# A two-layer decoder on eight cores: cross scores on 32-row parts, small denominators by query, a divided first load, and work moved between engines

### What does this kernel compute?

```python
x = x + mixer(_layernorm(x), ...)                 # L0 attn  ("m")
x = x + xattn0(_layernorm(x), ctx_1024, ...)      # L0 xattn ("x0")
x = x + moe(_layernorm(x), ...)                   # L0 ffn   ("s0", then 8 experts, 2 used)
x = x + attn1(_layernorm(x), ...)                 # L1 attn  ("s1")
x = x + xattn1(_layernorm(x), ctx_1024, ...)      # L1 xattn ("x1")
x = x + mlp(_layernorm(x), ...)                   # L1 ffn   ("f")

def _L0_xattn_ref(query, key, value, w_q, w_k, w_v, w_o, b_q, b_k, b_v, b_o):
    # 16 heads of 8 features
    q = split_heads(query @ w_q.T + b_q)
    k = split_heads(key @ w_k.T + b_k)
    v = split_heads(value @ w_v.T + b_v)
    attn = jax.nn.softmax(jnp.einsum('bhqd,bhkd->bhqk', q, k) / scale, axis=-1)
    ctx = jnp.einsum('bhqk,bhkd->bhqd', attn, v)
    return ctx.transpose(0, 2, 1, 3).reshape(B, -1, D_MODEL) @ w_o.T + b_o
```

### What was edited?

In the cross layers the exact scores run as eight matmuls of 32 rows and 256 query columns, on the 32-row part of the features that holds the four heads concerned, each for both tiles. Maxima lie in four groups of 32 columns, so that their subtraction runs on 32-row parts too. The values have a column of ones, so the denominators come with them; the result is copied, turned by query, divided there with a reciprocal of 16 numbers a query, turned back, and projected. The early pack is split in two, and the context comes inside another pack. The bf16 identity is written by ScalarE in the opening. Weights are centred in three places in place of one. Transposes, moments and roots go by tile. The key table and the values of x0 come after the mixer's residual work, and the mixer's steps on VectorE are interleaved. In s0 half of the keys are copied densely and spread by GpSimd.

```diff
-EARLY_COLS = [("ident", 128), ("wx", 128), ("wb", 128), ("win", 256),
-              ("pick", R), ("own4", 4), ("own16", NS), ("place8", R), ("lag", R * R)]
-MID_COLS = [("wc", 128), ("wout", 128), ("headmask", H), ("denpat", 64), ("x0bk", 1),
-             ("x0k", 128), ("x0v", 128), ("x0q", 128), ("x0o", 128)]
+EARLY_COLS = [("ident", 128), ("wx", 128), ("wb", 128)]
+SECOND_COLS = [("win", 256), ("pick", R), ("own4", 4), ("own16", NS), ("place8", R), ("lag", R * R)]
+MID_COLS = [("wc", 128), ("wout", 128), ("headmask", H), ("headrow", 1), ("x0bk", 1),
+             ("x0k", 128), ("x0v", 128), ("x0q", 128), ("x0o", 128), ("ctx", 2 * C)]
...
+            sp.dma_start(flat(x), x_in).then_inc(x_loaded, 16)
             sp.dma_start(early[:, :], early_in).then_inc(early_loaded, 16)
-            for a in range(2):
-                sp.dma_start(ctx2[:, a, :], ctx_in).then_inc(ctx_loaded, 16)
+            sp.dma_start(second[:, :], second_in).then_inc(second_loaded, 16)
...
-                pool.wait_ge(stats_ready.sem, stats_ready.at(L, 1))
-                pool.tensor_tensor(rstd[:, int(L == "s1"), :], veps[:, :], minus_half[:, 0, :], ALU.pow).then_inc(rstd_ready.sem, 1)
+                kind = int(L == "s1")
+                for t in range(T):
+                    pool.wait_ge(stats_ready.sem, stats_ready.at(L, t + 1))
+                    pool.tensor_tensor(rstd[:, kind, t:t + 1], veps[:, t:t + 1], minus_half[:, 0, 0:1], ALU.pow).then_inc(rstd_ready.sem, 1)
...
+            for L in CR:
+                mark(pool.memset(vx[L][:, :, :], 0.0))
+            blank(flat(qs["s0"]).bitcast(F32))
             mixer_deviation()
             pool.wait_ge(params_loaded, 16)
             pool.wait_ge(early_loaded, 16)
             pool.tensor_scalar(dskip_diag[:, :], col("ident"), col("dskip"), None, ALU.mult).then_inc(diag_ready, 1)
+            normalised("m")
+            settle()
+            for L in CR:
+                for a in range(2):
...
+                    pool.memset(vx[L][64 * a:64 * a + 64, :, 16 * a + 8:16 * a + 9], 1.0).then_inc(vx_blank, 1)
+            pool.wait_ge(vx_blank, 4)
             pool.wait_ge(powers_ready, 1)
             pool.wait_ge(mixer_blank, 5)
             pool.tensor_copy(own_states(1, R), power[:, :, 0:R - 1].rearrange("p (q m) r -> p q m r", m=4)).then_inc(carry_ready, 1)
-
-            pool.tensor_scalar(centre[:, :], col("ident"), -1.0 / D, None, ALU.add).then_inc(centre_ready, 1)
-            normalised("m")
+            pool.wait_ge(second_loaded, 16)
             pool.wait_ge(lag_own_ready, 1)
...
-            for L in CR:
-                pool.memset(vx[L][:, :, :], 0.0).then_inc(vx_blank, 1)
...
             pool.memset(gate[:, :, :], 0.0).then_inc(blanks, 1)
-            deviation("s0")
-            normalised("s0")
-            normalised_residual("s0", None)
...
+            deviation("s0")
+            pool.wait_ge(kdense_ready, 1)
+            for a in range(4):
+                if a == 2:
+                    pool.wait_ge(kdense_late, 1)
+                of = slice(32 * a, 32 * a + 32)
+                pool.tensor_copy(kz["s0"][of, :, :].rearrange("p (g a) s -> p g a s", a=4)[:, 2:4, a, :],
+                                 kdense[of, :].rearrange("p (g s) -> p g s", s=S)).then_inc(kz_spread, 1)
+            pool.wait_ge(kz_spread, 4)
+            normalised("s0")
+            normalised_residual()
...
-            act.activation(xnT[:, :], bank(TB)[:, 0:S], ACT.Identity, bias=col("lnb"), scale=col("lng")).then_inc(xnT_ready, 1)
+            act.wait_ge(early_loaded, 16)
+            act.copy(identb[:, :], col("ident")).then_inc(identb_ready, 1)
+            act.wait_ge(xz_filled, 1)
...
             def transposed(L, dst):
-                act.wait_ge(xT_filled.sem, xT_filled.at(L, T))
-                act.copy(dst[:, :], bank(TB)[:, 0:S]).then_inc(xT_ready.sem, 1)
+                for t in range(T):
+                    act.wait_ge(xT_filled.sem, xT_filled.at(L, t + 1))
+                    act.copy(dst[:, 128 * t:128 * t + 128], bank(XT[t])[:, 0:128]).then_inc(xT_ready.sem, 1)
 
...
-                def maxima(t):
-                    act.wait_ge(maxT_filled.sem, maxT_filled.at(L, t + 1))
-                    act.copy(negmaxT[:, 128 * t:128 * t + 128], bankb(MAXB[t])[0:16, 0:128]).then_inc(maxT_ready.sem, 1)
+                act.copy(qT[:, 128:256], bank(QT[1])[:, 0:128]).then_inc(qT_ready.sem, 1)
+                if L == "x0":
+                    act.wait_ge(weights_summed, 3)
+                    act.copy(wself[:, 192:384], bank(QT[1])[:, 256:448]).then_inc(weights_centred, 1)
+                    act.activation(mlab[:, :], bank(QT[1])[:, 448:449], ACT.Identity, bias=col("mlab")).then_inc(weights_centred, 1)
 
                 def probabilities(t, half):
                     n = 2 * t + half
                     act.wait_ge(s_filled.sem, s_filled.at(L, n + 1))
-                    act.activation(cross_p(n), bank(4 + n), ACT.Exp, scale=CROSS_SCALE).then_inc(p_ready.sem, 1)
-
-                maxima(0)
-                probabilities(0, 0)
-                maxima(1)
-                probabilities(0, 1)
-                probabilities(1, 0)
-                probabilities(1, 1)
+                    act.activation(cross_p(n).rearrange("p (b c) -> p b c", b=2), cross_scores(t, half), ACT.Exp, scale=CROSS_SCALE).then_inc(p_ready.sem, 1)
+
+                act.wait_ge(maxT_filled.sem, maxT_filled.at(L, 1))
+                act.copy(negmaxT[:, 0:128], bankb(MAXB[0])[:, 0:128]).then_inc(maxT_ready.sem, 1)
...
                 dve.wait_ge(y_filled, t + 1)
                 dve.tensor_tensor(y2[:, of], bank(YB[t])[:, 0:128], gated[:, of], ALU.mult).then_inc(y_ready, 1)
-            dve.wait_ge(rows_loaded, 16)
-            dve.wait_ge(q0_centred, 1)
-            context_values("x0")
             add_result("m")
...
+                    dve.wait_ge(rows_loaded, 16)
+                    dve.wait_ge(kT_ready.sem, kT_ready.at("x0", 1))
+                    context_values("x0")
 
                 dve.wait_ge(q_filled.sem, q_filled.at(L, 1))
...
-                if L == "x0":
-                    dve.tensor_copy(identb[:, :], col("ident")).then_inc(identb_ready, 1)
-                for t in range(T):
-                    dve.wait_ge(a_filled.sem, a_filled.at(L, t + 1))
-                    dve.tensor_reduce(negmax[:, t, :], psum[:, 2 * t:2 * t + 2, :].rearrange("p b (h c) -> p (b h) c", c=C), AX.X, ALU.max,
...
-
-                for t in range(T):
-                    dve.wait_ge(den_filled.sem, den_filled.at(L, t + 1))
-                    of = slice(128 * t, 128 * t + 128)
-                    mark(dve.reciprocal(rden[:, of], bank(DENB[t])[:, 0:128]))
-                for t in range(T):
-                    of = slice(128 * t, 128 * t + 128)
-                    dve.wait_ge(dve_step, done[0] - T + 1 + t)
+                dve.wait_ge(negmax_blank, 1)
+                dve.wait_ge(qTb_ready.sem, qTb_ready.at(L, 1))
+                dve.tensor_copy(qT[:, 0:128], bank(QT[0])[:, 0:128]).then_inc(qT_ready.sem, 1)
+                for half in range(2):
+                    dve.wait_ge(a_filled.sem, a_filled.at(L, half + 1))
...
+                    ins = dve.tensor_reduce(negmax[:, 0, 2 * half:2 * half + 2, 0:4], bank(half).rearrange("p (j e c) -> p j e c", e=4, c=C), AX.X, ALU.max,
+                                            negate=True)
...
+                        mark(ins)
+                    else:
+                        ins.then_inc(max_ready.sem, 1)
+                dve.wait_ge(a_filled.sem, a_filled.at(L, T + 1))
+                dve.tensor_reduce(negmax[:, 1, :, 0:4], psum[:, 2:4, :].rearrange("p b (h c) -> p (b h) c", c=C), AX.X, ALU.max,
+                                  negate=True).then_inc(max_ready.sem, 1)
+                dve.wait_ge(maxT_filled.sem, maxT_filled.at(L, 2))
+                dve.tensor_copy(negmaxT[:, 128:256], bankb(MAXB[1])[:, 0:128]).then_inc(maxT_ready.sem, 1)
+
+                def by_head_of(t):
+                    return bank(OXQ[t])[:, 0:S].rearrange("p (h e) -> p h e", e=16)
+
+                for t in range(T):
                     dve.wait_ge(o_filled.sem, o_filled.at(L, t + 1))
-                    dve.tensor_tensor(onT[:, of], bank(OB[t])[:, 0:128], rden[:, of], ALU.mult).then_inc(o_ready.sem, 1)
+                    dve.tensor_copy(oX[:, t, :], bank(OB[t])[:, 0:S]).then_inc(ox_ready.sem, 1)
+                for t in range(T):
+                    dve.wait_ge(ox_by_query.sem, ox_by_query.at(L, t + 1))
+                    mark(dve.reciprocal(rcross[:, t, :], by_head_of(t)[:, :, DEN]))
+                    settle()
+                    dve.tensor_tensor(onX[:, t, :].rearrange("p (h d) -> p h d", d=8), by_head_of(t)[:, :, 0:8],
+                                      rcross[:, t, :].unsqueeze(2).broadcast_to([128, H, 8]), ALU.mult).then_inc(onX_ready.sem, 1)
                 add_result(L)
 
...
-
-                    pe.wait_ge(centre_ready, 1)
```

(185 more changed lines are left out.)

289 lines of the change are left out of this document (159 added, 130 removed).

### What does the profiler show before the change?

How to read it: one execution, slowest core, us unless ns; L and a number is a source line. 1 busy time by engine, 2 the same in 40 slices (tenths; PEclk the granted TensorE clock), 3 DMA queues, 4 the chain that set the end, 5 groups by cost and what they waited for, 6 DMA issues and landing times.

```text
span 129.4 us, 2347 instructions; the slowest of 8 cores (125.2 to 129.4 us)
## 1 busy us (share of the span) xinstructions
PE 111.5 (86%) x883; PEld 73.2 (57%) x883; DVE 72.5 (56%) x205; ACT 63.9 (49%) x153; POOL 35.3 (27%) x64
## 2 busy tenths in 40 slices
PE   5799849779997677999999999767999979998892
PEld 2266734458785322345689998533345357786392
DVE  0745846970055988772454735769992444607601
ACT  4035331404111599779557377187979322246080
POOL 5653666991002960000045500300000013000400
PEclk9999996797569999999999999999999999999999
DMA  4899992000000000000000000000000000000001
GB/s 114 168 287 316 340 327 103 0 0 0 0 5 0 3 3 0 0 0 5 0 0 0 0 5 0 0 3 0 5 0 0 0 5 0 0 0 5 0 0 41
DMA packets 2587, 5.61 MB, mean 43 GB/s; under 512 B 656, under 2 KB 1296, under 8 KB 2320
## 3 DMA queue, kind: packets, MB, share of 16 engines
q1 hardware_dynamic: 2432, 5.45, 14.2%
q10 hardware_dynamic: 144, 0.01, 0.1%
HBM read 5.33 MB, written 0.13 MB: 42 GB/s over the span
## 4 chain that ended last, share of the span: by engine, by line
PE 47%; DVE 19%; issue 15%; ACT 7%; POOL 6%; DMA 4%; POOLq 1%; SPq 0%; DVEq 0%; ACTq 0%
PE psum L1408 7%; PE psum L1395 6%; PE psum L1507 5%; PE psum L1519 5%; DVE identb L912 5%; PE psum L1240 4%; DMA early<-weights_early 4%; PE psum L1357 3%; ACT kz_s L633 3%; DVE qs_s L986 2%; POOL rstd L443 2%; PE psum L1557 2%; POOL kall_x L471 1%; PE psum L1564 1%; PE psum L1261 1%
## 5 line engine op out<-in xcount | busy, mean ns | idle before, releaser
L443 POOL TENSOR_TENSOR rstd<-veps,minus_half 128x2 f32<-128x2 f32 x5 | 3.5, 708 | 57.8 <-DVE veps L775 57.8
L687 ACT ACTIVATE P<-psum 128x512 f32<-128x512 f32 x32 | 17.6, 603 | 3.4 <-PE psum L1395 3.0
L1100 PE MATMUL psum<-busy 128*128 128x512 bf16 (+1 forms) x52 | 14.6, 392 | 1.3 <-POOL busy L477 1.3
L992 DVE TENSOR_REDUCE qs_s<-psum 128x4 bf16<-128x1024 f32 x12 | 14.4, 1226 | 1.0 <-PE psum L1357 1.0
L1240 PE MATMUL psum<-qT,kall_x 128*128 128x128 f32 x64 | 11.7, 325 | 0.0
L1357 PE MATMUL psum<-kz_s,QA_s 128*128 128x512 bf16 x32 | 9.9, 381 | 2.0 <-ACT kz_s L633 0.8
L1395 PE MATMUL psum<-QM_s,kz_s 128*128 128x256 bf16 (+1 forms) x64 | 10.7, 274 | 0.8 <-ACT QM_s L692 0.4
L921 DVE RECIPROCAL rden<-psum 128x128 f32<-128x128 f32 x4 | 3.7, 942 | 13.4 <-PE psum L1261 13.4
L1240 PEld LDWEIGHTS psum<-qT,kall_x 128*128 128x128 f32 x64 | 9.5, 220 | 1.4 <-ACT qT L610 0.2
L1408 PE MATMUL psum<-P,vp_s 128*32 128x256 f32 x128 | 9.4, 388 | 0.0
L1100 PEld LDWEIGHTS psum<-busy 128*128 128x128 bf16 x52 | 5.5, 116 | 6.5 <-issue 3.2
(11 more groups left out here) (265 smaller groups left out, 212.9 us busy)
## 6 DMA issues: line engine op xcount, KB each, us to landing
w<-expert_w SPq DMA_DIRECT2D x2, 1024.0 KB, 12.3
fw<-mlp_w SPq DMA_DIRECT2D x2, 256.0 KB, 13.1
later<-weights_later SPq DMA_DIRECT2D x1, 487.0 KB, 10.3
later_rows<-bias_rows_later SPq DMA_DIRECT2D x1, 456.0 KB, 8.4
mid<-weights_mid SPq DMA_DIRECT2D x1, 424.5 KB, 6.5
late<-weights_late SPq DMA_DIRECT2D x1, 385.5 KB, 7.2
early<-weights_early SPq DMA_DIRECT2D x1, 370.0 KB, 4.8
rows<-bias_rows SPq DMA_DIRECT2D x1, 256.0 KB, 6.7
```

The lines of the kernel that those rows point to most:

```text
L687: act.activation(P[:, h:h + 2, kc, :], bank(at).rearrange("p (h s) -> p h s", h=2), ACT.Exp, scale=A["scale"]).then_inc(p_ready.sem, 1)
L992: dve.tensor_reduce(qs[L][:, h:h + QH, 0], psum[:, 2 * t:2 * t + 2, :].rearrange("p b (h c) -> p (b h) c", c=S), AX.X, ALU.max, negate=Tru ...
L1100: pe.matmul(bank(to)[:, 0:width], busy[:, 0:128], busy[:, 0:width], start=True, stop=True)
```

### How fast was the old version?

| what | value |
|---|---|
| time, median of 3 runs | 131.38 us (130.88 to 131.39) |
| time of the profiled execution | 131.24 us |
| span of the profiled execution, slowest core | 129.4 us (cores 125.2 to 129.4) |
| PE busy | 111.5 us, 86% |
| DVE busy | 72.5 us, 56% |
| ACT busy | 63.9 us, 49% |
| POOL busy | 35.3 us, 27% |
| chain that ended last | PE 47%, DVE 19%, issue 15%, ACT 7%, POOL 6%, DMA 4% |
| granted TensorE clock of the cores, share of full | 0.946 to 0.987 |

### Did it help?

The kernel now needs 11.9% less time.

The changed kernel takes 115.79 us, median of 4 runs (114.97 to 115.98), beside 131.38 us before: a ratio of 0.8812 (95% interval 0.8755 to 0.887), 15.6 us less. The forecast was 119.6 us, with a range of 115.5 to 125.0. In some executions of the experiments a whole die ran at a lower clock and lifted the median, so the text also compares single cores of the profiled executions, at like clock.

What follows compares the result with a forecast made beforehand. Each core was taken as one long chain through six layers, so removals count almost in full. Terms 3 + 3 + 4.6 + 1 + 1 + 0.4 = 13 us, less 1.2 for new waits, gave 119.6 us, range 115.5 to 125.0.

Steps and rivals of the forecast that it cites:

- Both cross layers, 2.3 us each: Both cross layers: 32-row scores nearly vanish behind the maxima and wide reciprocals go; 2.3 us less each, 4.6 in all.
- new tail: Cross layers: added copy, two turns by tile, small reciprocal and product and ScalarE copy, costing some 2.5 us.
- First cross layer, 3 us for the identity cast and the centrings: First cross layer: cast (6.17 us) leaves VectorE, query copies skip two of three centrings; 3 us less, not 6.
- the clock: Granted clock 0.78 in 32 to 45 us, at most 2.9 us lost; shorter waits may bring back 1 us.
- The opening, 3 us: Opening: early pack about halved, 2 us less; mixer's result ahead of key table and values, about 1 us more.
- The deduction of 1.2 us for new waits: Taken off the gain: GpSimd blanks before the first self layer's deviation; TensorE, less busy between waits, may lose clock longer.
- First self layer, 1 us: First self layer: ScalarE's key copies, 0.58 us each on the chain, go partly to GpSimd; 1 us less.
- 0.4 us for the tile-wise rest: Tile-wise tails and a tile-wise root, two instead of one: perhaps 0.4 us less net.

### Why the forecast held, and where its terms were off

**Main cause.** The time fell from 131.38 to 115.79 us, and two thirds of that is the two cross layers, 7.6 and 2.7 us on the slowest cores of the two profiles. The largest part that a run isolates is the exact scores on 32-row parts: with the scores put back on 128 rows alone, each cross layer took 2.1 us more (11.72 to 13.80 us and 11.88 to 13.97 us), and the cores ended at 114.9 to 115.5 us, where seven of eight end at 110.7 to 111.1 with the parts. That is over 4 us of the 15.6. Four matmuls of a quarter of the rows (eight records) took 0.71 us, and 1.89 us on all rows. The Trainium skill, in "TensorE: Matmul & The Clock Gate", section "Part 3: Packing small matmuls — row/col tiling", says that small matmuls on separate 32-row tiles of the array run concurrently; this trace agrees, at 1.89 / 0.71 = 2.7 times.

**Both cross layers, 2.3 us each.** The forecast said that on 32-row parts the scores nearly vanish behind the maxima, that the wide reciprocals go, and that a new tail costs some 2.5 us; from the first maximum to the projection 9.2 us would become about 7. They became 7.2, and the second cross layer gained 2.7 us from x to x. So the mechanism was right and the size near. What it did not say is where the gain lies. The scores alone are 2.1 of it, and everything else there (halved maxima, subtraction by parts, ones column, turned denominators, tile-wise tail) is worth 14.55 - 13.97 = 0.6 us. The new tail gained nothing by itself: from the end of the last exponential to the addition to x it took 2.57 us before and 2.80 after.

**First cross layer, 3 us for the identity cast and the centrings.** These two were sized too high and the clock too low. The layer gained 7.6 us on the slowest cores where 2.3 + 3 + 1 (the clock) = 6.3 were forecast. Take first core 2 before, which was at full clock after the rough scores, and core 0 after: 17.67 to 11.72 us, 5.95 less. The runs give these parts:

- the row parts 2.1 us, and 0.6 for the rest that the second cross layer also has;
- the centrings 1.0: with all of them put back ahead of the rough scores, the turn of the maxima came 6.38 us after x in place of 5.39;
- the held cast 1.1: with the cast alone moved to ScalarE in the kernel before, five cores with the same half clock took 16.54 to 16.65 us;
- the clock 1.2: two cores of that run held full clock and took 15.33 us.

They add up to 6.0, though they come from edits of two different kernels. The other 1.6 us on the slowest cores is clock as well: core 7 before lost 3.0 us to half clock from 31 to 37 us, core 4 after 1.4 us (13.12 in place of 11.72). So cast and centrings measured 2.1 us where 3 were forecast, and the clock 1.2 + 1.6 = 2.8 us where 1 was. That the forecast did not count the cast's 6.17 us in full was right. What makes the clock hold in the changed kernel, no run isolates.

**The move of the cast was not needed.** The forecast took the identity copy to ScalarE. With the cast put back on VectorE in the changed kernel, it took 0.47 us and the layer 11.72 us, no more than without it. In the kernel before, the same cast took 5.8 to 6.3 us while GpSimd ran its head selection and blanking beside it. The Trainium skill, in "SBUF — State Buffer", section "SBUF: two separate sides", says that VectorE and GpSimd share a port pair as an exclusive lock: between a GpSimd instruction and a VectorE instruction that uses the pair, the first to start keeps it and the other blocks. The two traces fit that, 0.47 us against 5.79, but no run shows that this cast used the pair, or which GpSimd instruction held it.

**The opening, 3 us.** It gained 3.0 us on the slowest cores, as forecast, and 3.6 between the quickest (17.71 to 14.11 us). The split was off. The transfer became 1.1 us shorter (4.81 to 3.74 us) and not 2. With the pack whole again the kernel took 116.68 us, 0.9 more, but in that run six cores also ran the opening's matmuls slowly, so the 0.9 is not the pack alone. What the key table's move gave alone was not tried.

**The deduction of 1.2 us for new waits.** It came only in part. TensorE's clock did fall in the first cross layer on the core that counts, 1.4 us, but not on the other seven. GpSimd's blanking held up nothing there: GpSimd was idle 1.33 us before the first self layer's root. On the late core TensorE ran the opening at about half speed (L1204 took 1.79 us, 1.03 on the other cores), so its x after the mixer came at 16.0 us where others had it at 14.1 to 14.5. With the constant-tile matmuls at the start 8 units of 128 columns longer, the kernel took 113.72 us: 2.1 us more was to be had. That filler removes TensorE's idle time before the first pack, and no core without that idle time was slow, but some with it were quick, so in these profiles the idle time is a condition and not the whole cause.

**First self layer, 1 us, and 0.4 us for the tile-wise rest.** By the traces, x to the first expert matmul took 24.8 us on core 0 after in place of 26.05 on core 2 before, 1.2 less. The MLP and store took 0.3 less on the slowest cores. Neither was isolated by a run.

**Why 3.8 us under the forecast.** The first cross layer gave 1.3 us more than its terms, the second 0.4, the stretch between the two 0.8, and nothing beyond these stages took back the 1.2 us. The clock's share of that is luck: the kernel before took 131.38 us, with one core in its profile that lost clock late, and 128.76 us at its quickest in later executions, against which the gain is 13.0 us.

### What carries over to other kernels?

Where a chain holds matmuls over few rows, put them on separate row parts and banks first; here it was worth more than everything else in the layer's new form. Look at what ran beside a long cast or copy before you price it, since the same instruction took 0.47 us in one place and 5.79 in another. With several cores, look at the last core's opening, because a gain that only the other seven have is not in the time. And compare cores at like clock: a run of one edit gave 1.1 or 2.3 us, depending on whether the clock had also changed.

### What did the runs show that was not expected?

- In the opening the granted clock read 1.00 from 4 to 10 us on both core 0 and core 4, while the same two matmuls (L1204, four records) took 1.03 and 1.79 us. Durations, not the clock row, showed the slow stretch.
- The record of a later VectorE instruction overlapped the held cast: before, on core 2, the reduce began at 24.64 us and the cast that stands ahead of it ended at 21.10 + 5.79 = 26.89. The first reduce lasted 2.25 us there, about 1.2 us elsewhere, so it ended together with the cast.
- The root by tile cost 0.55 us for one column (10 of them, 5.4 us) and 0.71 us for two at once (5, 3.5 us), so two single roots cost GpSimd 0.4 us more than one for both.
- Keeping TensorE busy 8 units longer made seven cores end 0.1 to 1.0 us later and still lowered the kernel's time by 2.1 us.
